# Row-block reads ahead of the exp, sums ahead of result steps, result steps later, in a kernel that weaves attention with expert layers

## The edit

In ScalarE's list the exp of a score step gets an entry of its own, "e", that stands behind the first expert steps of the beat, where the exp stood ahead of them. VectorE's "sum" for the score step before, which stood behind those expert steps, stands ahead of them, and so does chain step "c1". Result steps go in behind up steps 5, 7, 9, 11 and 13 of a visit instead of 2, 5, 8, 11 and 14; three still stand behind the GELU.

```diff
-                        if fm % 3 == 2 and d:
+                        if fm % 2 == 1 and 5 <= fm < 15 and d:
                             units.append(d.pop(0))
...
                 if b < len(stat):
                     order.append(("s",) + stat[b])
                     spent += 0.67
-                experts(per * (b + 0.4))
-                if chain and n in CHAIN and n:
-                    order.append((CHAIN[n], u, par))
+                if chain and n == 1:
+                    order.append(("c1", u, par))
                 if 1 <= b <= len(stat):
                     order.append(("sum",) + stat[b - 1])
+                experts(per * (b + 0.4))
+                if b < len(stat):
+                    order.append(("e",) + stat[b])
+                if chain and n in CHAIN and n > 1:
+                    order.append((CHAIN[n], u, par))
...
                     for st in order:
                         kind = st[0]
-                        if kind == "s":
+                        if kind == "e":
                             n = nth[st]
                             s.wait_ge(rmax, n + 1)
                             if n >= 2:
                                 s.wait_ge(es_free, n - 1)
-                            s.activation(es[n % 2][:], unit(place[st]), AF.Exp, bias=rn[:, n % 4:n % 4 + 1]).then_inc(es_done, 1)
+                            s.activation(es[n % 2][:], unit(place[("s",) + st[1:]]), AF.Exp, bias=rn[:, n % 4:n % 4 + 1]).then_inc(es_done, 1)
```

## What the kernel has to compute

```python
def step(carry, kv):                     # 32 key blocks of 64, for each head
    o, m, l = carry
    s = q @ kj.T * scale
    m_new = maximum(m, s.max(-1))
    p = exp(s - m_new)
    alpha = exp(m - m_new)
    l_new = alpha * l + p.sum(-1)
    o_new = (alpha * o + p @ vj) / l_new  # divided in every step
...
h1 = gelu(einsum('bth,efh->btef', x, w1) + b1)      # exact GELU, F = 4096
expert_outputs = einsum('btef,ehf->bteh', h1, w2) + b2
mixed = sum(take_top2(expert_outputs) * topk_weights)
x = x + attention(xn) + mixed
```

## Baseline

| | us |
|---|---|
| median of 3 runs (lowest to highest) | 4393.15 (4229.51 to 4395.94) |
| profiled execution: its time | 4212.36 |
| its span, slowest core (all cores) | 4210.6 (4190.2 to 4210.6) |
| TensorE matmul busy | 3309.2 (79%) |
| VectorE busy | 2249.2 (53%) |
| ScalarE busy | 1864.1 (44%) |
| granted TensorE clock, mean of a core | 0.930 to 0.933 |

### Its profile

The page is one execution under the profiler, slowest core; times in us unless marked ns, Lnnn a source line. Parts: engine busy times, 40 slices in busy tenths (PEclk is TensorE's granted clock), DMA queues, the critical chain, the costliest instruction groups (busy, mean ns, idle before and its releaser), DMA issues. The chain is left out here.

```text
span 4210.6 us, 65591 instructions; the slowest of 8 cores (4190.2 to 4210.6 us)
## 1 busy us (share of the span) xinstructions
PE 3309.2 (79%) x22884; PEld 2145.5 (51%) x22884; DVE 2249.2 (53%) x3299; ACT 1864.1 (44%) x2286; POOL 779.9 (19%) x797
## 2 busy tenths in 40 slices
PE   6788778689778877777877778777787787787886
PEld 3335555466333355655555555555555554555662
DVE  4542111112365356677777777777677677761115
ACT  1201111111121144456766666666666676664540
POOL 2002222222010022222121112111111111111212
PEclk9899989889999989999999999999999999999998
DMA  7163777863554625563443363243435444446529
GB/s 175 35 145 113 139 150 141 164 131 98 141 193 115 151 65 112 110 122 84 96 96 74 77 127 82 57 96 76 112 96 111 104 104 98 94 100 143 128 95 318
DMA packets 185132, 491.08 MB, mean 117 GB/s; under 512 B 79623, under 2 KB 92583, under 8 KB 160240
## 3 DMA queue, kind: packets, MB, share of 16 engines
q0 software_dynamic: 94208, 264.28, 33.8%
q1 hardware_dynamic: 90608, 222.62, 15.5%
HBM read 1249.74 MB, written 134.74 MB: 329 GB/s over the span
## 5 line engine op out<-in xcount | busy, mean ns | idle before, releaser
L1611 PE MATMUL psum<-l_xgt,wA 128*128 128x256 bf16 x5888 | 790.6, 282 | 308.3 <-ACT hraw L1658 217.3
L1637 ACT ACTIVATE es<-psum,rn 128x1024 f32<-128x1024 f32 x512 | 570.9, 1116 | 702.3 <-DVE rn L1706 687.0
L1611 PEld LDWEIGHTS psum<-l_xgt,wA 128*128 128x128 bf16 x5888 | 579.0, 101 | 564.5 <-issue 408.4
L1623 PE MATMUL psum<-wA,l_h 128*128 128x256 bf16 x5888 | 724.7, 278 | 77.7 <-ACT hraw L1658 69.9
L137 POOL DMA_INDIRECT wA<-l1w,wrow x368 | 375.6, 1021 | 2041.1 <-PE psum L1611 1247.3
L1703 DVE TENSOR_REDUCE mx<-psum 128x16 f32<-128x1024 f32 x512 | 624.9, 1221 | 182.8 <-PE psum L1563 172.8
L1623 PEld LDWEIGHTS psum<-wA,l_h 128*128 128x128 bf16 x5888 | 580.6, 100 | 249.3 <-issue 142.1
L1712 DVE TENSOR_REDUCE sg<-es 128x16 f32<-128x1024 f32 x512 | 623.3, 1217 | 32.1 <-ACT es L1637 26.1
L1651 ACT ACTIVATE pt<-psum 128x1024 bf16<-128x1024 f32 x512 | 523.9, 1023 | 124.9 <-PE psum L1579 124.1
L1658 ACT ACTIVATE hraw<-psum,l_b 128x256 f32<-128x256 f32 x736 | 342.9, 476 | 131.8 <-PE psum L1611 130.3
L1579 PE MATMUL psum<-qa,ka 128*128 128x512 bf16 x1024 | 316.9, 392 | 76.7 <-ACT es L1637 69.9
(11 more groups left out here) (262 smaller groups left out, 3024.2 us busy)
## 6 DMA issues: line engine op xcount, KB each, us to landing
s_y<-e_y SPq DMA_DIRECT2D x46, 512.0 KB
s_yp<-l_y SPq DMA_DIRECT2D x46, 512.0 KB
l_y<-s_yp SPq DMA_DIRECT2D x46, 512.0 KB
s_y<-l_y SPq DMA_DIRECT2D x46, 512.0 KB
wA<-shared POOLq DMA_DIRECT2D x12, 1024.0 KB
s_xgt<-l_xgt SPq DMA_DIRECT2D x23, 512.0 KB
l_xgt<-s_xgt SPq DMA_DIRECT2D x23, 512.0 KB
n_xr<-x SPq DMA_DIRECT2D x16, 512.0 KB, 4.8
```

Of the source, the lines that this page charges most:

```text
L1611: mm = t.matmul(slot(place[st]), wA[:, w0:w0 + 128], xgt[vis % 2][:, k * 256:(k + 1) * 256], start=(k == 0), stop=(k == KT - 1))
L1623: mm = t.matmul(slot(place[st]), h[vis % 2][:, fm * 256 + tl * 128:fm * 256 + (tl + 1) * 128], wA[:, w0:w0 + 256], start=(fm == 0), stop=( ...
L1637: s.activation(es[n % 2][:], unit(place[st]), AF.Exp, bias=rn[:, n % 4:n % 4 + 1]).then_inc(es_done, 1)
```

## On the chip

Faster: a run takes 4.6% less time than it did.

| | before | after |
|---|---|---|
| runs, us | 4311.33 median (4225.4 to 4395.94, 4 runs) | 4040.47 median (4021.15 to 4154.44, 4 runs) |
| profiled execution: its time | 4212.36 | 4027.97 |
| its span, slowest core (all cores) | 4210.6 (4190.2 to 4210.6) | 4026.2 (3968.4 to 4026.2) |
| TensorE matmul busy | 3309.2 | 3267.5 |
| granted TensorE clock, mean of a core | 0.930 to 0.933 | 0.939 to 0.947 |

Ratio 0.9539, 95% interval 0.9469 to 0.9608: faster by 4.6%. In some executions of either kernel the cores of a die ran at a lower granted clock (0.854 to 0.861 in the run of 4154.44); the medians hold them, the ratios here leave them out.

What follows compares the result with a forecast made beforehand. TensorE, losing time in PSUM waits, was taken as the longest engine from about 1300 us to the tail. Gains of 182 and 31 us, together 213, off 4229.51 us gave 4016 us, range 3890 to 4185.

Steps and rivals of the forecast that it cites:

- The reads behind the exp: ScalarE reads row blocks while VectorE forms the maximum; 55% of TensorE's 331.4 us of waits for this reading goes, 182 us.
- The later result steps: Result steps three up steps later give reloaded output rows more time; up steps' 62.4 us l_y wait halves, 31 us.
- The cautions: Limits on the gain: GELU still blocks ScalarE, up steps may wait for VectorE's sum, exp waits of 69.9 us stay or grow.
- the waits for the score step's exp would stay or grow: TensorE's waits for an exp, 69.9 us before, were to stay or grow.
- TensorE would wait more for VectorE: An up step may now wait for a sum on VectorE; no size given.
- The feared opposite case: Exp behind unfinished up steps holds scores longer, 0.25 us lost in each of about 512 score steps: 4358 us; slower 0.07.

## Review

### Why the prediction came out right

The forecast was 4016 us, 213 us less than the kernel before, and the range held the time; the profiled execution went from 4212.36 to 4027.97 us, and the ratio over the runs was 0.954. The direction and the total were right. The shares were not.

**The cause.** Two parts of the change do most of the work, each by shortening TensorE's waits in the stage that weaves attention with the experts (2607 to 2399 us, median of the cores). ScalarE's exp behind the row-block reads: alone it gave a ratio of 0.974 and a stage 125 us shorter, with the waits for row-block reads down from 339 to 212 us. Later result steps: alone they gave 0.973 and a stage 94 us shorter. Taking the exp out of the whole change costs 74 us of the stage (2399 to 2473), taking out the later result steps 85 us (2399 to 2484). The third part, VectorE's sum ahead of the expert steps, is small: alone it gave 0.990 and a stage 46 us shorter, and beside the moved exp it took nothing more off the stage.

**The reads behind the exp: mechanism right, share too large.** The prediction took 55% of 331 us of such waits, 182 us, as the gain of reading row blocks ahead of the exp. With the whole change these waits did fall from 339 to 162 us, by 177; but the exp alone removed 127 of them.

**The later result steps: the term that was mis-sized.** The prediction gave them 31 us, half of the up steps' 62 us wait for the reloaded output rows. Alone they did take 35 us out of the waits for output rows, about what it said. But they also took 40 us out of the row-block waits, and 30 us out of TensorE's busy time. Placed just as close together but early in the visit, they gave a ratio of 1.000: the waits for row-block reads only moved from up steps (217 to 106 us) to result steps (70 to 177 us). So close spacing alone is not enough: at the same spacing the late place gains and the early one doesn't. Whether the spacing adds to the lateness was not separated. With the whole change the waits for output rows are down by 10 us only, since exp and sum together, without the later result steps, raised them from 77 to 100 us; a plausible reading is that the stage runs faster while the store and reload take as long.

**The clock: a term that was missing.** The same matmuls were busy for 48 us less (2064 to 2016), at a mean granted clock of 0.97 where it was 0.95 on the core compared (core 5). By the clock's record the stage spent 271 us at the lower level before and 168 us after (medians of the cores), and TensorE was busy for 214 and 136 us of that. Behind a wait of 16.2 us the matmuls of an up step started 0.213 us apart, at the higher level 0.109 us; an estimate from these is that the clock gave half of the 78 us, 39 of the 48. Over the eight kernels busy time falls with the sum of all waits, from 540 us of waits and 2064 us busy to 371 and 2016. The number of long waits doesn't sort them: on that core 11 lasted over 4 us before, 5 with the later result steps alone and 4 after, but 11 also with the whole change less the later result steps, where busy time was 36 us below that of before, and 15 with them early, where it was 2 us below. Which waits bring the lower level is therefore not shown. What is shown is that fewer waits went with a shorter busy time as well, so their removal gave back more than their own length.

**The cautions.** That the waits for the score step's exp would stay or grow was right: 90 to 98 us with the whole change, 110 with the exp alone. That TensorE would wait more for VectorE came true in a small way: its waits for VectorE to read output products out of PSUM rose from 15 to 30 us, with the whole change and with the exp alone. With the sum alone they stayed at 15 us, so the moved sum was not the reason. The feared opposite case, scores held so long that each score step loses 0.25 us and the time becomes 4358 us, did not come: with the exp alone the growth of 20 us over 512 score steps is 0.04 us each.

**How the total came right.** 182 and 31 made 213. The stage lost 209 us (2607.5 to 2398.5); 169 us less of waits (540 to 371) and 48 us less of busy time answer to it, 8 us too many, since each figure is a median and the waits leave out some pauses. The kernel's time, which is that of its slowest core, fell by 184 us in the profiled execution. The exp was put too high by some 57 us where it acts alone (182 against 125), the result steps too low by 63 (31 against 94), and the two errors cancelled. That the total came out so near was luck; that both parts would gain was not.

**What stays open.** Later result steps alone take the waits of up steps 5, 8, 11 and 14 for row-block reads from 126 to 24 us, while the result steps' own waits rise by 65. Why some 40 us of row-block waits are gained on balance is not settled; it was not tried with one result step moved at a time. What the exp and the later result steps give together without the sum was not run either. After the whole change 44 us of the up steps' waits for row-block reads are left at up step 2 of a visit, which waited 56 before.

### What to carry to other kernels

When an engine that walks through a list in order stands at an entry whose operand is late, look for entries behind it that are ready and that free a buffer for the bottleneck engine, and put those first; count the price on the delayed entry, here 0.04 us a step. Give steps that need a store and a reload, or the output of another long step, a later place, and don't judge a placement by one line's wait: result steps set closer and earlier halved one wait and more than doubled another, for nothing. Price waits of TensorE at more than their length where the granted clock falls behind them (here 48 us of busy time went with 169 us of waits), and test the parts of a change one by one even when the total agrees with the forecast.

### What the runs showed of the hardware

TensorE's granted clock is part of what a better order gains: 48 us of busy time went at an unchanged count of matmuls, beside 169 us of waits, and by the estimate above some 39 of the 48 came as a faster clock, nearly a fifth of the 209 us that the stage lost. Behind the wait of 16.2 us the matmuls ran at the lower of the two levels for 4.6 us (from 3866.33 to 3870.9 us; a matmul of 256 columns took 0.421 us there and 0.273 us right after) before the higher one came back.
